# A four-stage transformer kernel on eight cores: the own delta is written by softplus in its PSUM bank and copied to SBUF, and the orders between the mixtures are written anew

## The chip, the cores and the metric
One program runs on all eight NeuronCores of one Trainium2 chip. Each core has TensorE (PE in the profile; its weight loads are PEld), VectorE (DVE), ScalarE (ACT), GpSimd (POOL) and SyncE (SP), which here only issues DMAs. The metric is the device time of the slowest core in microseconds (us); lower is better.

## The reference, cut to what matters
The input is 4 batches of 1,024 tokens of width 128. Four stages follow, each with a layernorm before and after and a residual: linear attention, a mixture of 16 experts, a selective scan, and a mixture of 8 experts. The scan stage is this, along the tokens l of a batch:

```
x = resid * rsqrt(mean(resid*resid) + eps) * norm_w
skip = x @ skip_w.T
x = silu(causal_conv4(x @ in_w.T) + conv_b)          # 256 channels e
delta = softplus(x @ Wd1.T @ Wd2_w.T + Wd2_b)
B = x @ WB.T ; C = x @ WC.T                          # 16 states n
h[l,e,n] = exp(delta[l,e] * A[e,n]) * h[l-1,e,n] + delta[l,e] * x[l,e] * B[l,n]
y[l,e] = sum_n h[l,e,n] * C[l,n]  + x * W_D
out = resid + (y * silu(skip)) @ out_w.T
```

## The kernel before, in words
Eight cores share four batches, two cores per batch. Each core computes the results of its own 512 tokens, but it also holds the 512 tokens before them (zero for the first core of a pair), so that it needs nothing from another core. In the code the earlier half is group g = 0 and the own half is g = 1. Channels stand on the 128 partitions, in two halves h = 0 and 1; 512 tokens stand along the free axis. A tile of 128x512 float32 fills one of the eight PSUM banks.

The scan stage has two parts. For the earlier half only the state at its end is needed. `suffix_sums` (L1306) makes the suffix sums of delta, and for each state n of 16 ScalarE's `power` (L949) takes an exponential of them, GpSimd's `power_product` (L663, the multiply is L670) multiplies it with delta times x of the earlier half, and VectorE's `gather` (L1314, L1324) multiplies it with the row of B and sums over the tokens into `entry`. For n of 0, 3, 6, 9 (`SUMMED`) the power stays in PSUM and VectorE's `weigh_row` (L1329, L1335) makes the product. For the own half, GpSimd's `input_product` (L673, L682) makes delta times x times the row of B, ScalarE's `decay` (L972, L981) writes exp(delta * A) to PSUM, VectorE's `scan_step` (L1339, L1350) scans, and the state times the row of C is made by VectorE (`output_product`, L1353, L1361) or, for n of 1, 4, 7, 10, 13, by GpSimd (L685, L693). TensorE spreads row n of B or C over all partitions into PSUM (`spread_B`, `spread_C`, L1665), ScalarE copies the own rows of B and five rows of C to SBUF (L990, L1000), and TensorE adds the 16 products up (`add_state`, L1675). `gate` (L1364) ends it.

`ssm_prep` exists once on each engine; its parts are steps ('sprep', g, part). In part 7 TensorE multiplies Wd2 into two PSUM banks (L1653). In part 8 ScalarE applies softplus and writes delta, `mdl`, to SBUF (L940). In part 9 VectorE makes `mdx`, delta times x (L1303 for the own half). `decay` writes to the same two banks, 3 and 5 (`S_DEC` is `S_PREP[1]`), that hold the own delta's input.

What each engine does in which order is written out by hand in `ORDER`, one list per engine; a step such as ('power', 12) or ('B', 1, 3) calls the function of that name. Each function waits on semaphores for its inputs and for buffers to come free, and its engine stands still until they are there. 'split' and 'low' prepare the weights and the hidden values of the mixtures as two parts each: ScalarE makes the first, GpSimd subtracts for the second (L702, L703, L710). ScalarE needs a table for each kind of function; `table` (L731) loads one where another is held (L734). 'warm' steps on TensorE are matmuls without use for the result.

The waits that decide the order around the change are these:

```python
# spread_B(g, n), kk = N * g + n
elif kk < N + 2:
    pe.wait_ge(MAM["half_gathered"], 2 * (kk - 1))
# input_product(n)
pool.wait_ge(MAM["delta_x_ready"], 4)
pool.wait_ge(MAM["b_copied"], n + 1)
# decay(0)
act.wait_ge(MAM["delta_ready"], 2 * GROUPS)
```

## Time and profile before
| | |
|---|---|
| median of 3 runs | 276.01 us (275.73 to 276.58) |
| the profiled execution | 274.6 us |
| its span, slowest of eight cores | 272.8 us (cores: 269.6 to 272.8) |
| PE / DVE / ACT / POOL busy | 87% / 76% / 62% / 62% of the span |
| own delta times x (L1303) | 139.06 to 142.54 us |
| first scan of the own half (L1350) | 149.06 us |
| the gate (L1372) | 200.92 us |

The profile is of one execution, on its slowest core, core 3. Times are microseconds from the first instruction. The stages on this core: attention until about 50 us, the first mixture until about 105, the scan stage until about 208, the second mixture until the end. "Busy" leaves out waits. PEclk is the clock that TensorE was granted, as a share of 2.4 GHz. In a timeline, consecutive instructions of one group are merged, so "x4" with 10.24 us is the time from the first one's start to the last one's end. The bracket behind a row gives the idle time of the engine before it and what ended it.

### The profile page before, as it was taken

The numbers are of one execution on the slowest core, as the hardware profiler recorded it, in microseconds if no ns is written. First come the engines' busy times: TensorE is split into PE (matmuls) and PEld (weight loads), VectorE is DVE, ScalarE is ACT, GpSimd is POOL, SyncE is SP. The second block draws the span as 40 slices with busy tenths as digits, with TensorE's granted clock in tenths as the row PEclk, the third lists the DMA queues.
The fourth block names the chain that finished last, engine by engine and source line by source line (L and its number), as shares of the span: only waits on it lengthen the run. The fifth ranks groups of instructions, "written<-read, shape, count | busy, mean of one in ns | idle before, by whom it ended". The sixth has DMA issues, their size and how long they took to land.

```text
span 272.7 us, 3283 instructions; the slowest of 8 cores (269.6 to 272.8 us)
## 1 busy us (share of the span) xinstructions
PE 237.2 (87%) x834; PEld 133.6 (49%) x834; DVE 208.0 (76%) x458; ACT 167.9 (62%) x351; POOL 168.2 (62%) x163
## 2 busy tenths in 40 slices
...
DMA packets 6472, 8.74 MB, mean 32 GB/s; under 512 B 2163, under 2 KB 5043, under 8 KB 6454
## 3 DMA queue, kind: packets, MB, share of 16 engines
...
q14 instruction: 11, 0.09, 0.1%
...
## 4 chain that ended last, share of the span: by engine, by line
PE 62%; ACT 10%; POOL 10%; DVE 10%; issue 6%; POOLq 0%; DVEq 0%; ACTq 0%
PE PS L1566 8%; PE PS L1675 8%; PE PS L1481 6%; PE PS L1485 6%; PE PS L1482 6%; PE PS L1405 4%; PE PS L1416 4%; POOL routed_parts L710 3%; POOL mdB L682 3%; ACT mpow L969 3%; PE PS L1665 2%; PE PS L1543 2%; DVE mdB L1324 2%; PE PS L1653 2%; DVE mh L1350 2%
## 5 line engine op out<-in xcount | busy, mean ns | idle before, releaser
L1665 PE MATMUL PS<-mparts,pickr 128*128 128x512 f32 x48 | 27.4, 636 | 19.6 <-DVE mdB L1324 10.8
L1350 DVE TENSOR_TENSOR_SCAN mh<-PS,entry,mdB 128x512 f32<-128x512 f32 x32 | 38.4, 1263 | 2.8 <-POOL mdB L682 2.8
L682 POOL TENSOR_TENSOR mdB<-mdx,ys 128x1024 f32<-128x1024 f32 x16 | 37.3, 2359 | 2.4 <-ACT ys L990 2.4
L1481 PE MATMUL PS<-z,wsplit 128*128 128x512 f32 x80 | 36.9, 461 | 0.1
L1266 DVE TENSOR_TENSOR hidden<-PS,silu 128x512 f32<-128x512 f32 x40 | 27.0, 685 | 11.1 <-ACT silu L863 4.0
L863 ACT ACTIVATE silu<-PS 128x512 f32<-128x512 f32 x40 | 23.6, 594 | 18.9 <-PE PS L1485 18.8
L1275 DVE TENSOR_TENSOR hidden<-PS,hidden 128x512 f32<-128x512 f32 x38 | 25.8, 688 | 10.7 <-PE PS L1543 10.3
L1482 PE MATMUL PS<-z,wsplit 128*128 128x512 f32 x80 | 31.6, 395 | 0.0
L1485 PE MATMUL PS<-z,wsplit 128*128 128x512 f32 x80 | 31.6, 395 | 0.0
L1675 PE MATMUL PS<-mP,ident 128*128 128x512 f32 x60 | 30.5, 655 | 0.0
L670 POOL TENSOR_TENSOR mdB<-mpow,mdx 128x1024 f32<-128x1024 f32 x12 | 28.9, 2436 | 1.9 <-ACT mpow L969 1.7
L981 ACT ACTIVATE PS<-mdl,aneg 128x512 f32<-128x512 f32 x32 | 21.9, 690 | 12.2 <-DVE mh L1350 12.1
L1665 PEld LDWEIGHTS PS<-mparts,pickr 128*128 128x128 f32 x48 | 10.7, 231 | 35.1 <-DVE mdB L1324 18.1
L572 POOL TENSOR_TENSOR vx<-mvy,eps 128x4 f32<-128x4 f32 (+1 forms) x8 | 1.6, 197 | 42.1 <-DVE mvy L1073 42.1
L703 POOL TENSOR_TENSOR wsplit<-raw,wsplit 128x256 fp32r<-128x256 f32 x31 | 22.5, 734 | 7.8 <-ACT wsplit L810 7.8
L1324 DVE SCALAR_TENSOR_TENSOR mdB<-PS,mdB 128x512 f32<-128x512 f32 x32 | 20.4, 686 | 8.0 <-POOL mdB L670 6.8
L1566 PE MATMUL PS<-hidden,raw 128*128 128x512 f32 x52 | 25.4, 596 | 0.0
L1405 PE MATMUL PS<-onesb 128*128 128x512 bf16 x89 | 22.5, 410 | 1.6 <-DVE bias L1101 1.6
L638 POOL TENSOR_TENSOR akv<-aphi,av 128x1024 f32<-128x1024 f32 x8 | 15.6, 1948 | 9.4 <-DVE aphi L1132 6.4
L1675 PEld LDWEIGHTS PS<-mP,ident 128*128 128x128 f32 x60 | 12.9, 216 | 14.7 <-issue 13.4
L734 ACT ACT_TABLE_LOAD x15 | 19.2, 1283 | 1.0 <-PEq L1793 0.7
L1481 PEld LDWEIGHTS PS<-z,wsplit 128*128 128x128 f32 x80 | 15.1, 189 | 6.9 <-issue 2.9
(190 smaller groups left out, 498.8 us busy)
## 6 DMA issues: line engine op xcount, KB each, us to landing
...
```

The costliest lines, as they stand in the source:

```text
L670: pool.tensor_tensor(mdB[:, n % 3], mpow[:, j % DECAYS], mdx[:, 0], ALU.mult)\
L682: pool.tensor_tensor(mdB[:, kk % 3], mdx[:, 1], mBs[n % 2].rearrange("p (o t) -> p o t", o=1).to_broadcast([P, 2, GW]), ALU.mult).then_inc ...
L1266: dve.tensor_tensor(buf["hidden"][:, kk % HIDDEN, :], bank(M_UP[kk % 2]), buf["silu"][:, kk % 2, :], ALU.mult)\
L1324: dve.scalar_tensor_tensor(mdB[:, n % 3, h, :], bank(S_POWER[h] if n in SUMMED else S_B[n % 2]), 1.0, mdB[:, n % 3, h, :], ALU.mult, ALU.m ...
L1350: dve.tensor_tensor_scan(mh[:, n % 3, h, :], bank(S_DEC[h]), mdB[:, kk % 3, h, :], entry[:, h, n:n + 1], ALU.mult, ALU.add).then_inc(MAM[" ...
L1405: mm(bank(k), onesb[:, :], onesb[:, :].rearrange("p (o t) -> p o t", o=1).to_broadcast([P, 4, P]), start=True, stop=True)
L1481: mm(dst, w[0], x[:, 0], start=start, stop=False)
L1482: mm(dst, w[1], x[:, 0], start=False, stop=False)
L1485: return mm(dst, w[0], x[:, 1], start=False, stop=stop)
L1566: mm(bank(M_SUM), raw[:, s, b, 2, :], buf["hidden"][:, kk % HIDDEN, :], start=(k == 0), stop=(k == B - 1)).then_inc(f["block_added"], 1)
L1665: return mm(bank(k), pickr[:, j:j + 1].to_broadcast([P, P]), mparts[:, g, :], start=True, stop=True)
L1675: r = mm(bank(S_SUM[h]), ident[:, :], mP[:, weighed_slot(n), h, :], start=False, stop=(h == 1 and n == ADDED[-2]))
```

## The change
Three functions change. ScalarE's part 8 for the own half writes softplus into the PSUM bank that it reads. A new part 9 on ScalarE copies both halves to SBUF, and it is the copy that now raises `delta_ready`. VectorE's product reads the PSUM bank in place of the SBUF copy; its wait is on `delta_ready` as before. The first decay waits for the product, since it overwrites the bank. The decays go on reading the SBUF copy.

All four lists are in a new order in places. Around the hand-over: TensorE's part 7 stands behind power row 12 in place of row 9, part 5 behind row 4 in place of row 6; ScalarE's powers 14 and 15 stand ahead of softplus; decay 0 stands behind the copy of own row 0; VectorE's part 9 stands behind gather 14 in place of gather 12. In the scan loop output 0 stands ahead of scan 1 and output 3 ahead of scan 4, rows and adds of TensorE are interleaved anew, and 'residual' of ScalarE comes earlier. GpSimd's splits 4, 5 and 6 all stand behind output 13. In the first mixture (steps with 0, 1) single steps change places on TensorE, VectorE and ScalarE; in the second, single steps of ScalarE (splits, silu, high) and of VectorE ('total', 'inverse', 'weight' ahead of product 1). No other instruction is added or removed than ScalarE's two copies.

```diff
@@ -104,29 +104,29 @@
...
-        ('split', 1, 2), ('power', 2), ('power', 3), ('power', 4), ('power', 5), ('split', 1, 3), ('sprep', 1, 4),
-        ('power', 6), ('power', 7), ('power', 8), ('power', 9), ('power', 10), ('power', 11), ('sprep', 1, 7),
-        ('sprep', 1, 6), ('power', 12), ('power', 13), ('sprep', 1, 8), ('power', 14), ('power', 15), ('decay', 0),
-        ('B', 0), ('B', 1), ('B', 2), ('decay', 1), ('split', 1, 4), ('B', 3), ('decay', 2), ('C', 1),
-        ('split', 1, 5), ('B', 4), ('decay', 3), ('decay', 4), ('B', 5), ('B', 6), ('decay', 5), ('B', 7), ('C', 4),
-        ('decay', 6), ('decay', 7), ('B', 8), ('residual',), ('B', 9), ('C', 7), ('decay', 8), ('B', 10),
-        ('decay', 9), ('decay', 10), ('B', 11), ('B', 12), ('C', 10), ('decay', 11), ('B', 13), ('decay', 12),
-        ('B', 14), ('split', 1, 6), ('B', 15), ('decay', 13), ('C', 13), ('decay', 14), ('decay', 15), ('skip',),
+        ('split', 1, 2), ('power', 2), ('split', 1, 3), ('power', 3), ('power', 4), ('power', 5), ('sprep', 1, 4),
+        ('power', 6), ('power', 7), ('power', 8), ('power', 9), ('power', 10), ('sprep', 1, 7), ('sprep', 1, 6),
+        ('power', 11), ('power', 12), ('power', 13), ('power', 14), ('power', 15), ('sprep', 1, 8), ('sprep', 1, 9),
+        ('B', 0), ('decay', 0), ('B', 1), ('C', 1), ('B', 2), ('decay', 1), ('B', 3), ('decay', 2), ('B', 4),
+        ('decay', 3), ('decay', 4), ('B', 5), ('B', 6), ('residual',), ('decay', 5), ('B', 7), ('decay', 6), ('C', 4),
+        ('B', 8), ('B', 9), ('decay', 7), ('split', 1, 4), ('C', 7), ('decay', 8), ('B', 10), ('decay', 9),
+        ('decay', 10), ('B', 11), ('split', 1, 5), ('B', 12), ('split', 1, 6), ('C', 10), ('decay', 11), ('B', 13),
+        ('decay', 12), ('B', 14), ('B', 15), ('decay', 13), ('C', 13), ('decay', 14), ('decay', 15), ('skip',),
...
@@ -152,14 +152,14 @@
...
-        ('weigh_row', 6), ('gather', 6), ('gather', 7), ('gather', 8), ('sprep', 1, 6), ('weigh_row', 9),
-        ('gather', 9), ('gather', 10), ('gather', 11), ('gather', 12), ('sprep', 1, 9), ('gather', 13),
-        ('gather', 14), ('gather', 15), ('scan', 0), ('scan', 1), ('output', 0), ('scan', 2), ('scan', 3),
-        ('output', 2), ('scan', 4), ('output', 3), ('scan', 5), ('scan', 6), ('output', 5), ('output', 6),
+        ('weigh_row', 6), ('gather', 6), ('gather', 7), ('gather', 8), ('weigh_row', 9), ('sprep', 1, 6),
+        ('gather', 9), ('gather', 10), ('gather', 11), ('gather', 12), ('gather', 13), ('gather', 14),
+        ('sprep', 1, 9), ('gather', 15), ('scan', 0), ('output', 0), ('scan', 1), ('scan', 2), ('scan', 3),
+        ('output', 2), ('output', 3), ('scan', 4), ('scan', 5), ('scan', 6), ('output', 5), ('output', 6),
...
@@ -194,21 +194,21 @@
...
-        ('B', 0, 0), ('warm', 2, 1, 2), ('warm', 3, 1, 2), ('warm', 32, 1, 2), ('B', 0, 1), ('B', 0, 2),
-        ('sprep', 1, 1), ('sprep', 1, 3), ('B', 0, 3), ('sprep', 1, 4), ('B', 0, 4), ('B', 0, 5), ('B', 0, 6),
-        ('sprep', 1, 5), ('B', 0, 7), ('B', 0, 8), ('B', 0, 9), ('sprep', 1, 7), ('B', 0, 10), ('B', 0, 11),
-        ('B', 0, 12), ('B', 0, 13), ('B', 0, 14), ('B', 0, 15), ('C', 0), ('C', 1), ('B', 1, 0), ('B', 1, 1),
-        ('B', 1, 2), ('B', 1, 3), ('B', 1, 4), ('B', 1, 5), ('C', 2), ('C', 3), ('B', 1, 6), ('add', 0), ('B', 1, 7),
-        ('B', 1, 8), ('C', 4), ('add', 2), ('add', 1), ('add', 3), ('C', 5), ('C', 6), ('C', 7), ('B', 1, 9),
-        ('B', 1, 10), ('B', 1, 11), ('add', 5), ('add', 4), ('C', 8), ('C', 9), ('B', 1, 12), ('add', 6),
-        ('B', 1, 13), ('C', 10), ('C', 11), ('add', 8), ('C', 12), ('add', 7), ('add', 9), ('B', 1, 14), ('B', 1, 15),
-        ('skip',), ('C', 13), ('add', 11), ('add', 10), ('C', 14), ('C', 15), ('add', 12), ('add', 14), ('add', 13),
-        ('add', 15), ('residual', 1), ('residual', 0), ('warm', 1, 4, 3), ('out', 1), ('out', 0), ('warm', 11, 4, 3),
+        ('down', 0, 1, 6), ('down', 0, 1, 7), ('sprep', 0, 7), ('down', 0, 1, 8), ('result', 0, 1), ('B', 0, 0),
+        ('warm', 2, 1, 2), ('warm', 3, 1, 2), ('warm', 32, 1, 2), ('B', 0, 1), ('B', 0, 2), ('sprep', 1, 1),
+        ('sprep', 1, 3), ('B', 0, 3), ('sprep', 1, 4), ('B', 0, 4), ('sprep', 1, 5), ('B', 0, 5), ('B', 0, 6),
+        ('B', 0, 7), ('B', 0, 8), ('B', 0, 9), ('B', 0, 10), ('B', 0, 11), ('B', 0, 12), ('sprep', 1, 7),
+        ('B', 0, 13), ('B', 0, 14), ('B', 0, 15), ('C', 0), ('C', 1), ('B', 1, 0), ('B', 1, 1), ('B', 1, 2),
+        ('B', 1, 3), ('B', 1, 4), ('B', 1, 5), ('C', 2), ('C', 3), ('add', 0), ('B', 1, 6), ('B', 1, 7), ('C', 4),
+        ('add', 2), ('add', 1), ('add', 3), ('C', 5), ('C', 6), ('B', 1, 8), ('B', 1, 9), ('B', 1, 10), ('C', 7),
+        ('B', 1, 11), ('C', 8), ('add', 5), ('B', 1, 12), ('C', 9), ('add', 4), ('add', 6), ('C', 10), ('add', 8),
+        ('B', 1, 13), ('C', 11), ('C', 12), ('add', 7), ('add', 9), ('B', 1, 14), ('B', 1, 15), ('skip',), ('C', 13),
+        ('C', 14), ('C', 15), ('add', 11), ('add', 10), ('add', 12), ('add', 14), ('add', 13), ('add', 15),
+        ('residual', 1), ('residual', 0), ('warm', 1, 4, 3), ('out', 1), ('out', 0), ('warm', 11, 4, 3),
...
@@ -229,14 +229,14 @@
...
-        ('residual',), ('split', 1, 0), ('split', 1, 1), ('weigh_power', 1), ('weigh_power', 2), ('weigh_power', 4),
-        ('weigh_power', 5), ('split', 1, 2), ('split', 1, 3), ('weigh_power', 7), ('weigh_power', 8),
+        ('residual',), ('split', 1, 0), ('split', 1, 1), ('weigh_power', 1), ('split', 1, 2), ('weigh_power', 2),
+        ('weigh_power', 4), ('weigh_power', 5), ('split', 1, 3), ('weigh_power', 7), ('weigh_power', 8),
-        ('output', 7), ('split', 1, 4), ('input', 11), ('input', 12), ('input', 13), ('output', 10), ('input', 14),
-        ('input', 15), ('output', 13), ('split', 1, 5), ('deviation', 2, 0, 0), ('deviation', 2, 1, 0),
-        ('deviation', 2, 0, 1), ('split', 1, 6), ('deviation', 2, 1, 1), ('prep', 1, 0, 0), ('prep', 1, 1, 0),
+        ('output', 7), ('input', 11), ('input', 12), ('input', 13), ('output', 10), ('input', 14), ('input', 15),
+        ('output', 13), ('split', 1, 4), ('split', 1, 5), ('split', 1, 6), ('deviation', 2, 0, 0),
+        ('deviation', 2, 1, 0), ('deviation', 2, 0, 1), ('deviation', 2, 1, 1), ('prep', 1, 0, 0), ('prep', 1, 1, 0),
...
@@ -423,7 +423,7 @@
             "scale_input", "scale_step", "residual_scale", "ln_ready", "ln_transposed", "lnT_copied", "conv_ready", "carry_ready", "skip_ready",
             "tap_copied", "tap_added",
             "skip_silu_ready", "x_silu_ready", "dbc_ready", "d1_copied", "bc_copied", "bc_part_ready",
-            "d2_ready", "delta_ready", "delta_x_ready", "b_spread", "b_copied", "c_spread",
+            "d2_ready", "delta_ready", "own_delta_ready", "delta_x_ready", "b_spread", "b_copied", "c_spread",
             "suffix_ready", "power_ready", "powers_weighed", "row_weighed", "half_gathered",
             "dB_ready", "decay_ready", "half_scanned", "dve_c_ready", "c_copied", "pool_c_ready", "state_added",
             "gated_ready", "last_added", "centered", "out_proj_ready", "residual_ready")}
@@ -937,8 +937,13 @@
                     table(SOFTPLUS)
                     for h in range(2):
                         act.wait_ge(MAM["d2_ready"], 2 * g + h + 1)
-                        act.activation(mdl[:, g, h, :], bank(S_PREP[g][1 - h]), ACT.Softplus, bias=bd2[:, h:h + 1])\
-                           .then_inc(MAM["delta_ready"], 1)
+                        act.activation(mdl[:, g, h, :] if g == 0 else bank(S_PREP[g][1 - h]), bank(S_PREP[g][1 - h]),
+                                       ACT.Softplus, bias=bd2[:, h:h + 1])\
+                           .then_inc(MAM["delta_ready" if g == 0 else "own_delta_ready"], 1)
+                if part == 9:
+                    for h in range(2):
+                        act.wait_ge(MAM["own_delta_ready"], h + 1)
+                        act.activation(mdl[:, 1, h, :], bank(S_PREP[g][1 - h]), ACT.Copy).then_inc(MAM["delta_ready"], 1)
 
             def skip():
                 table(SILU)
@@ -977,7 +982,7 @@
                     if due(n):
                         act.wait_ge(MAM["half_scanned"], 2 * (n - 1) + h + 1)
                     else:
-                        act.wait_ge(MAM["delta_ready"], 2 * GROUPS)
+                        act.wait_ge(MAM["delta_x_ready"], 2 * GROUPS)
                     act.activation(bank(S_DEC[h]), mdl[:, 1, h, :], ACT.Exp, scale=aneg[:, h, n:n + 1])\
                        .then_inc(MAM["decay_ready"], 1)
 
@@ -1300,7 +1305,7 @@
                             r = dve.scalar_tensor_tensor(mdx[:, g, h], mdl[:, g, h], carry[:, 0:1], mxs[:, h, :],
                                                          ALU.mult, ALU.mult)
                         else:
-                            r = dve.tensor_tensor(mdx[:, g, h], mdl[:, g, h], mxs[:, h, :], ALU.mult)
+                            r = dve.tensor_tensor(mdx[:, g, h], bank(S_PREP[g][1 - h]), mxs[:, h, :], ALU.mult)
                         r.then_inc(MAM["delta_x_ready"], 1)
 
             def suffix_sums():
```

## Rows read from the trace of the kernel before

**Rows 1.** The page: busy time by engine (share of the span); the group of the scans.
```profile
PE 237.2 (87%) x834; PEld 133.6 (49%) x834; DVE 208.0 (76%) x458; ACT 167.9 (62%) x351; POOL 168.2 (62%) x163
...
L1350 DVE TENSOR_TENSOR_SCAN mh<-PS,entry,mdB 128x512 f32<-128x512 f32 x32 | 38.4, 1263 | 2.8 <-POOL mdB L682 2.8
```

**Rows 2.** Windows: us, busy of five engines, granted clock, DMA share, GB/s.
```profile
80.00:100.00 20.00, 20.00 (x65) 10.62 (x64) 13.36 (x25) 10.88 (x18) 1.60 (x4) 1.00 0.01 1
...
134.00:140.00 6.00, 4.09 (x6) 1.36 (x5) 4.95 (x16) 5.96 (x9) 5.79 (x4) 0.50 0.00 0
...
172.00:176.00 4.00, 3.62 (x5) 1.56 (x6) 4.00 (x5) 3.27 (x6) 4.00 (x3) 0.60 0.00 0
...
190.00:202.00 12.00, 12.00 (x32) 5.64 (x31) 11.73 (x12) 6.30 (x9) 8.21 (x5) 1.00 0.01 1
220.00:240.00 20.00, 19.19 (x70) 11.78 (x69) 11.86 (x18) 9.03 (x25) 9.08 (x14) 1.00 0.20 61
```

**Rows 3.** Timeline of VectorE, 134 to 150 us: start, duration, engine, line.
```profile
135.39 0.69 DVE L1324 SCALAR_TENSOR_TENSOR mdB<-PS,mdB 128x512 f32<-128x512 f32 x1 [1.05 <-PE PS L1665]
...
139.06 3.48 DVE L1303 TENSOR_TENSOR mdx<-mdl,mxs 128x512 f32<-128x512 f32 x2
...
149.06 1.28 DVE L1350 TENSOR_TENSOR_SCAN mh<-PS,entry,mdB 128x512 f32<-128x512 f32 x1 [2.85 <-POOL mdB L682]
```

**Rows 4.** Timeline of GpSimd, 124 to 152 us.
```profile
125.00 9.30 POOL L670 TENSOR_TENSOR mdB<-mpow,mdx 128x1024 f32<-128x1024 f32 x4 [1.72 <-ACT mpow L969]
134.52 10.24 POOL L670 TENSOR_TENSOR mdB<-mpow,mdx 128x1024 f32<-128x1024 f32 x4 [0.21 <-DVE mdB L1324]
146.66 6.98 POOL L682 TENSOR_TENSOR mdB<-mdx,ys 128x1024 f32<-128x1024 f32 x3 [1.90 <-ACT ys L990]
```

**Rows 5.** Three lines of VectorE: duration in ns, least/median/most.
```profile
L1303 DVE TENSOR_TENSOR mdx<-mdl,mxs x2: 727/1778/2829, 139.1 to 139.7; 128x512 f32<-128x512 f32 x2
...
L1335 DVE TENSOR_TENSOR mdB<-PS,mdx x4: 1221/1224/1225, 108.3 to 131.8; 128x1024 f32<-128x1024 f32 x4
...
L1266 DVE TENSOR_TENSOR hidden<-PS,silu x40: 658/684/693, 49.2 to 262.2; 128x512 f32<-128x512 f32 x40
```

**Rows 6.** Timeline of TensorE, 128 to 150 us.
```profile
130.78 3.78 PE L1653 MATMUL PS<-md,wd 64*128 64x512 f32 x4 [1.23 <-ACT md L931]
134.49 1.22 PE L1665 MATMUL PS<-mparts,pickr 128*128 128x512 f32 x2
...
143.82 2.08 PE L1665 MATMUL PS<-mparts,pickr 128*128 128x512 f32 x4 [3.82 <-DVE mdB L1324]
```

**Rows 7.** Timeline of ScalarE, 126 to 150 us.
```profile
133.44 1.28 ACT L734 ACT_TABLE_LOAD   x1
134.73 1.27 ACT L940 ACTIVATE mdl<-PS,bd 128x512 f32<-128x512 f32 x2
...
145.93 0.60 ACT L990 ACTIVATE ys<-PS 128x512 f32<-128x512 f32 x1 [4.87 <-PE PS L1665]
```

**Rows 8.** Timelines of VectorE and TensorE, 172 to 183 us.
```profile
180.56 1.22 DVE L1361 TENSOR_TENSOR mP<-mh,PS 128x1024 f32<-128x1024 f32 x1 [1.00 <-PE PS L1675]
...
172.72 5.29 PE L1675 MATMUL PS<-mP,ident 128*128 128x512 f32 x8
...
178.55 1.88 PE L1675 MATMUL PS<-mP,ident 128*128 128x512 f32 x4
```

**Rows 9.** Timelines of TensorE and VectorE, 186 to 204 us.
```profile
195.44 5.39 PE L1675 MATMUL PS<-mP,ident 128*128 128x512 f32 x12
...
200.92 0.70 DVE L1372 TENSOR_TENSOR PS<-PS,mP 128x512 f32<-128x512 f32 x1 [0.16 <-PE PS L1675]
```

**Rows 10.** Timelines of GpSimd and TensorE, 200 to 211 us.
```profile
205.00 0.20 POOL L572 TENSOR_TENSOR vx<-mvy,eps 128x2 f32<-128x2 f32 x1 [6.65 <-DVE mvy L1073]
...
208.45 0.72 POOL L703 TENSOR_TENSOR wsplit<-raw,wsplit 128x256 fp32r<-128x256 f32 x1
...
204.39 6.42 PE L1405 MATMUL PS<-onesb 128*128 128x512 bf16 x29
```

More of the change, by code:

```diff
@@ L106 @@
         ('moe_result', 0, 0), ('silu', 0, 1, 2), ('silu', 0, 1, 3), ('sprep', 0, 0), ('silu', 0, 1, 4),
[L107 to L108 removed]
+        ('silu', 0, 1, 5), ('sprep', 0, 2), ('sprep', 0, 3), ('silu', 0, 1, 6), ('silu', 0, 1, 7), ('sprep', 0, 4),
+        ('silu', 0, 1, 8), ('sprep', 0, 6), ('sprep', 0, 7), ('sprep', 0, 8), ('sum', 0, 1), ('moe_result', 0, 1),
@@ L126 @@
-        ('split', 1, 19), ('high', 1, 1, 15), ('high', 1, 1, 16), ('silu', 1, 1, 18), ('split', 1, 20),
-        ('split', 1, 21), ('high', 1, 1, 17), ('silu', 1, 1, 19), ('high', 1, 1, 18), ('silu', 1, 1, 20),
-        ('high', 1, 1, 19), ('silu', 1, 1, 21), ('high', 1, 1, 20), ('high', 1, 1, 21), ('sum', 1, 0), ('sum', 1, 1),
-        ('moe_result', 1, 0), ('moe_result', 1, 1)],
+        ('split', 1, 7), ('silu', 1, 1, 5), ('silu', 1, 1, 6), ('silu', 1, 1, 7), ('split', 1, 8), ('split', 1, 9),
@@ new lines @@
+        ('split', 1, 10), ('split', 1, 11), ('silu', 1, 1, 8), ('silu', 1, 1, 9), ('high', 1, 1, 8),
+        ('silu', 1, 1, 10), ('high', 1, 1, 9), ('split', 1, 12), ('split', 1, 13), ('silu', 1, 1, 11),
+        ('split', 1, 14), ('silu', 1, 1, 12), ('high', 1, 1, 10), ('high', 1, 1, 11), ('split', 1, 15),
+        ('silu', 1, 1, 13), ('split', 1, 16), ('split', 1, 17), ('high', 1, 1, 12), ('silu', 1, 1, 14),
+        ('silu', 1, 1, 15), ('high', 1, 1, 13), ('high', 1, 1, 14), ('silu', 1, 1, 16), ('silu', 1, 1, 17),
@@ L130 @@
+        ('split', 1, 18), ('split', 1, 19), ('high', 1, 1, 15), ('high', 1, 1, 16), ('silu', 1, 1, 18),
+        ('split', 1, 20), ('split', 1, 21), ('high', 1, 1, 17), ('silu', 1, 1, 19), ('high', 1, 1, 18),
+        ('silu', 1, 1, 20), ('high', 1, 1, 19), ('silu', 1, 1, 21), ('high', 1, 1, 20), ('high', 1, 1, 21),
+        ('sum', 1, 0), ('sum', 1, 1), ('moe_result', 1, 0), ('moe_result', 1, 1)],
     'dve': [
```

23 lines of the change are left out of this document (7 added, 16 removed).

## The prediction
> **What bounds the kernel now.** I read the page first: TensorE is busy for 87% of the span, VectorE 76%, GpSimd and ScalarE 62% each [rows 1]. These are averages over stages, so I cut the span into windows [rows 2]. In the first mixture (80 to 100 us) TensorE is busy 20.00 of 20 us; in the second (220 to 240) 19.19. In between, around 140 us, its granted clock is 0.50 (the 1.2 GHz level) and it mostly waits. That is where the change sits, so next I read the wait chain and each engine's own timeline there.
>
> The hand-over from the gathers (GpSimd multiplies powers, VectorE gathers) to the scans runs as follows. VectorE's product of the own delta with x takes 3.48 us for two instructions [rows 3]: one of 0.73, one of 2.83 [rows 5]. The last three gather pairs stand behind it, 142.46 to 146.2. TensorE's spread of own B row 0 waits until gather 14 is through (144.98); it is the last of the four matmuls at 143.82 [rows 6]. ScalarE, idle for 4.87 us, copies it at 145.93 [rows 7]; GpSimd, idle for 1.90 us, starts own input 0 at 146.66 [rows 4]; VectorE, idle for 2.85 us, starts scan 0 at 149.06 [rows 3]. From gather 14's end to GpSimd's start: 1.68 us. From there to the scan: 2.40.
>
> Then VectorE scans almost without a gap, 32 scans of 1.26 us plus products [rows 1], until TensorE's closing adds, which are saturated (12.00 of 12 us, 190 to 202 [rows 2]) and end 0.16 us after VectorE is ready: the gate at 200.92 waits for them [rows 9].
>
> **The change, part by part.**
>
> *Product from PSUM.* Why was the second half 2.83 us? It started at about 139.7; four GpSimd products with both operands in SBUF run around it and take 10.24 us, where an undisturbed four take 9.30 [rows 4]. So the two engines took turns: each waited for the other's whole instruction. With one operand in PSUM no such wait shows: the PSUM row times x products lasted 1.221 to 1.225 us (four of them) while GpSimd worked, and a PSUM by SBUF product of the same shape takes 0.684 (40 of them) [rows 5]. New price: 2 x 0.65 = 1.3 us, 2.2 less, and up to 0.9 off GpSimd's train. The Trainium skill (SBUF — State Buffer, "Who interferes with whom") states that a VectorE instruction with two SBUF inputs contends with a GpSimd instruction that reads SBUF and that one with at most one SBUF input, outside two-port modes, does not; the 2.83 us row agrees.
>
> *ScalarE's copies.* Two more instructions of 0.60 us (the row copy, same shape and kinds [rows 7]). Not free by itself: the wait of the product is still on the counter that the copy raises. Their cover is worked out below.
>
> *Orders, replayed from 125 us.* GpSimd's weighed power 7 starts at 125.00 because ScalarE's power 7 ends then; nothing ahead of ScalarE changes in sum (one split against powers), so this point stays. The next products follow at 2.33 pitch [rows 4]. GpSimd's power 12 needs gather 9, which ends at 134.15 instead of 134.26: start 134.4, then 136.75, 139.1, 141.4, end 143.75 (before 144.7).
> TensorE: the Wd2 matmuls now stand behind power row 12, not 9. Row 10 is free of them, so the 1.05 us that VectorE waited at 135.39 [rows 3] goes: gather 10 ends at 135.4, row 12 goes out there, and the Wd2 matmuls run 136.05 to 139.8 (3.78 us at the half clock [rows 6]). Row 13 is queued behind them: 139.8, and gather 13 starts 0.9 later as at 134.49 to 135.39, at 140.7. It ends at 141.9, gather 14 at 143.15 (before 144.98). Now the product pair to 144.4, gather 15 to 145.65.
> ScalarE: powers 11 to 15 come before softplus; power 15 waits for GpSimd's power 12 (136.75) and ends at 138.1. Table load 1.28, softplus waits for the second Wd2 bank (139.85), ends 140.7, copies end 141.9: 1.25 us before VectorE asks for them at 143.15. That is the cover; past 1.25 us each microsecond more is a loss in full, since gather 15, input 0 and decay 0 all stand behind.
> Own row 0 may leave after gather 14: 143.15 + 1.68 = 144.85 for input 0 (delta times x ready 144.4), scan 0 at 144.85 + 2.40 = 147.25, **1.8 us earlier**.
>
> *Decay 0.* It now waits for the product (its output overwrites the bank), and stands behind the copy of row 0: 144.8 + table load 1.28 + 0.64 = 146.7 for the first half, 147.35 for the second, against scans at 147.25 and 148.4. Cover 0.5 us, cost 0. Row 1's copy stands behind it (147.4 to 148.0 against 147.09 to 147.7 before), input 1 ends at 150.35 and scan 1 is now behind output 0, at 150.75: cost 0, cover 0.4.
> The load's price is from rows: 1.28 us at 133.44 and softplus at 134.73, at once [rows 7]. The Trainium skill (ScalarE: Activation LUTs, "What ACT_TABLE_LOAD costs") gives 2.66 us for each switch, drain included; the rows show no such drain, and by it decay 0 would end 1.38 later. A rival below takes that case.
>
> *Scan loop.* VectorE work from scan 0 to the last product: 16 pairs at 2.36, 10 products at 1.12, one split pair 1.28, together 50.2 us; before it took 51.7 (149.06 to 200.76), 1.00 of the difference being the wait at 180.56 for add 6 [rows 8]. There TensorE ran add 5 and 4 at half clock: eight matmuls in 5.29 us, where four take 1.88 at full clock [rows 8]; the clock was 0.60 there after a nearly idle stretch [rows 2]. In the new order add 5 can go at 169.9 (output 6 at 169.4), after a similar idle stretch, again about 1.7 us dearer than at full clock, then row 12 (behind ScalarE's copy of row 10, 172.7), add 4, add 6 to 178.5. Output 9 would be due at 177.55, so the wait of 1.0 recurs. GpSimd keeps ahead by 0.7 to 2 us.
> Closing adds: row 15 of C waits for the C13 copy (189.9); five adds and a half follow at 1.72 each. The one the gate needs ends at 199.0, the gate starts at 199.2 against 200.92: **1.7 us** of the 1.8 arrive.
>
> *Splits 4, 5, 6 on GpSimd* move into its idle time after output 13 (6.65 us idle before, 3 x 0.69 used). Split 6 stood between two deviations (208.45, 0.72 us, [rows 10]) and held the last by 0.36. But TensorE is on its 29 warm-up matmuls (6.42 us) until 210.65, when the transposes come [rows 10]. So 0.1 of it counts; between 0 and 0.36.
>
> *First and second mixture.* TensorE's list is the same work in another order and has no gap where it was changed (80 to 100 [rows 2]); VectorE and ScalarE move taps and silu against each other by 1.3 us and the Wd2 matmuls there still find their input early. In the second, TensorE's order is untouched; it waits for 0.81 us in all of 220 to 240 [rows 2], for a split behind a load. Cost 0, bounds -0.8 and +0.5.
>
> Sum: 1.7 + 0.1 = 1.8. The profiled execution took 274.6 for a span of 272.8; it would take 272.8. The median of the runs is 276.0, 1.4 above that one, so 274.2.
>
> **Rivals.**
> *A, more: the closing chain is not the limit.* If TensorE keeps its full clock at add 5, the wait at output 9 goes too: 1.0 more, 2.8 in sum, **273.2**. For it: TensorE is busy a little more evenly. Against: the clock fell in the same place before.
> *B, no change: the gain is given back at TensorE's end.* Its closing adds are saturated; if the rows of B and C, which wait for ScalarE's copies, hold it as long as before (skip and C13 no earlier), 0.0 to 0.8 is left: **275.7**. The same result comes if the chain that leads to scan 0 is longer by 1 to 1.8 than my replay, softplus behind power 15 being the tightest place.
> *C, the table load is dear:* decay 0 first half at 146.7 + 1.38 = 148.1, scan 0 0.85 later, gain 0.95: **275.1**.
> *D, slower: TensorE stays at 1.2 GHz over the closing adds.* An add costs 3.44 there instead of 1.72. One add more at that level than before cancels the gain, two make 274.2 + 3.4 = **277.6**. For it: the replay leaves TensorE mostly idle from 165 to 169.9 and in short pieces after it. Against: it needs more than the stretch of 172 to 176 showed.
> *E, the product still takes turns with GpSimd though it reads PSUM:* it would end with GpSimd's train, near 145.1 instead of 144.4, input 0 0.3 later; gain 1.5, **274.5**. The gathers ahead of it are what moves row 0. This lies inside the forecast's range.
>
> **How the numbers follow.** The forecast with E (gain 1.2 to 2.4, 273.6 to 274.8): 0.55. A (2.4 to 3.6): 0.18. B: 0.13. C: 0.05. D: 0.09. About 0.3%, 0.8 us, is what a measurement of this kernel can tell from no change. Faster: forecast, A and C, 0.78; same: B, 0.13; slower: D, 0.09. Range: from A's end with the second mixture's 0.8 partly in it (3.4 gained, 272.6) to B's middle (0.4 gained, 275.6); what lies beyond is D and half of B.
>
> **What would show it.** Two VectorE products near 0.68 us at L1308 or so, after gather 14; no GpSimd power product above 2.4 us; Wd2 matmuls after row 12; softplus and copies done 1 us or more before the product; scan 0 some 1.8 us earlier than 149.06; a table load between copy of row 0 and decay 0 and no wait of scan 0 for decay; gate about 1.7 earlier; split 6 gone from between the deviations. I am wrong if VectorE waits for the copy, if scan 0 waits for ScalarE, or if the half clock reaches further into the adds.

## The result and the profile after

The changed kernel takes 272.7 us in the median of 11 runs (271.52 to 275.48), the kernel before 275.95 beside it (275.0 to 276.67). The ratio is 0.9907, 95% interval 0.9879 to 0.9935: faster by 2.6 us (1.8 to 3.3), where 1.8 was forecast. The two medians differ by 3.25 us, at the upper end of that interval; I go by the ratio. Ratios here leave out executions over 1.5% above the fastest of their kernel: none of these eleven, two of six in experiment 1. The profiled execution took 273.39 us for a span of 271.6.

The slowest core of this profile is core 1. After their first instruction the cores need different times to reach the scan stage (124.3 to 127.3 us after, 123.9 to 125.0 before). So I don't compare clock readings but distances from one event whose lead-up is the same in both kernels: the start of GpSimd's product with power 7, at 125.00 before [rows 4] and at 127.34 after. All times "behind power 7" below are taken from there.

The page after: busy time by engine, and the group of the scans (busy, mean ns, idle before them).
```profile
PE 238.1 (88%) x834; PEld 133.3 (49%) x834; DVE 205.5 (76%) x458; ACT 168.9 (62%) x353; POOL 167.0 (61%) x163
...
L1355 DVE TENSOR_TENSOR_SCAN mh<-PS,entry,mdB 128x512 f32<-128x512 f32 x32 | 38.3, 1263 | 1.7 <-POOL mdB L682 1.7
```
VectorE has 2.5 us less busy time and GpSimd 1.2 less; the instructions are the same in number, and the product pair alone accounts for 2.2 of the 2.5. The idle time in front of the scans is 1.7 in place of 2.8 [rows 1].

The three timelines of the hand-over after, first VectorE:
```profile
143.18 0.69 DVE L1329 SCALAR_TENSOR_TENSOR mdB<-PS,mdB 128x512 f32<-128x512 f32 x1 [2.73 <-PE PS L1670]
...
145.63 1.28 DVE L1308 TENSOR_TENSOR mdx<-PS,mxs 128x512 f32<-128x512 f32 x2
...
149.78 1.28 DVE L1355 TENSOR_TENSOR_SCAN mh<-PS,entry,mdB 128x512 f32<-128x512 f32 x1 [1.65 <-POOL mdB L682]
```
GpSimd:
```profile
127.34 18.72 POOL L670 TENSOR_TENSOR mdB<-mpow,mdx 128x1024 f32<-128x1024 f32 x8 [1.73 <-ACT mpow L974]
147.39 2.35 POOL L682 TENSOR_TENSOR mdB<-mdx,ys 128x1024 f32<-128x1024 f32 x1 [1.33 <-ACT ys L995]
150.52 2.37 POOL L682 TENSOR_TENSOR mdB<-mdx,ys 128x1024 f32<-128x1024 f32 x1 [0.77 <-ACT ys L995]
```
TensorE and ScalarE:
```profile
138.57 3.78 PE L1658 MATMUL PS<-md,wd 64*128 64x512 f32 x4
142.28 1.22 PE L1670 MATMUL PS<-mparts,pickr 128*128 128x512 f32 x2
144.54 2.08 PE L1670 MATMUL PS<-mparts,pickr 128*128 128x512 f32 x4 [1.04 <-DVE mdB L1329]
```
```profile
141.85 1.24 ACT L940 ACTIVATE PS<-PS,bd 128x512 f32<-128x512 f32 x2
143.00 1.08 ACT L946 ACTIVATE mdl<-PS 128x512 f32<-128x512 f32 x2
146.66 0.60 ACT L995 ACTIVATE ys<-PS 128x512 f32<-128x512 f32 x1 [2.57 <-PE PS L1670]
147.28 1.28 ACT L734 ACT_TABLE_LOAD   x1
148.57 1.30 ACT L986 ACTIVATE PS<-mdl,aneg 128x512 f32<-128x512 f32 x2
```
The product pair is 1.28 us in place of 3.48 [rows 3, 5]. GpSimd's eight products are one run of 18.72 us; before they took 9.30, a gap of 0.22 and 10.24 [rows 4], 19.76 in all. VectorE's long wait is now a single one of 2.73 in front of gather 13, which stands behind the Wd2 matmuls at TensorE's half clock. Input 0 starts 20.05 us behind power 7, before 21.66: **1.61 us earlier**. Scan 0 follows 2.39 behind it, before 2.40.

The scan loop and the gate after: VectorE and TensorE, 168 to 201 us.
```profile
172.03 7.15 DVE L1355 TENSOR_TENSOR_SCAN mh<-PS,entry,mdB 128x512 f32<-128x512 f32 x6
179.10 2.33 DVE L1366 TENSOR_TENSOR mP<-mh,PS 128x1024 f32<-128x1024 f32 x2
...
200.68 0.70 DVE L1377 TENSOR_TENSOR PS<-PS,mP 128x512 f32<-128x512 f32 x1 [0.27 <-PE PS L1680]
```
```profile
172.76 2.84 PE L1680 MATMUL PS<-mP,ident 128*128 128x512 f32 x4
175.84 0.73 PE L1670 MATMUL PS<-mparts,pickr 128*128 128x512 f32 x2 [0.23 <-ACT ys L995]
176.41 3.59 PE L1680 MATMUL PS<-mP,ident 128*128 128x512 f32 x8
```
No output product carries a bracket: the wait of 1.00 at output 9 [rows 8] did not come back. From scan 0 to the gate VectorE took 50.90 us; core 3 of before took 51.86. This is **1.0 us** more.

Around the second mixture, GpSimd and TensorE after:
```profile
197.93 2.09 POOL L703 TENSOR_TENSOR wsplit<-raw,wsplit 128x256 fp32r<-128x256 f32 x3
204.76 0.20 POOL L572 TENSOR_TENSOR vx<-mvy,eps 128x2 f32<-128x2 f32 x1 [4.74 <-DVE mvy L1078]
...
204.14 6.42 PE L1410 MATMUL PS<-onesb 128*128 128x512 bf16 x29
210.40 0.60 PE L1481 MATMUL PS<-ident,zm 128*128 128x128 f32 x4
```
Split 6 has left the deviations, but the warm-up matmuls last the same 6.42 us [rows 10], and the mixture's first block starts 11.87 us behind the gate, before 11.88. Windows of the two mixtures, after:
```profile
80.00:100.00 20.00, 20.00 (x70) 11.24 (x68) 14.95 (x33) 9.39 (x18) 1.60 (x4) 1.00 0.00 1
...
220.00:240.00 20.00, 20.00 (x74) 12.62 (x73) 12.41 (x19) 9.55 (x25) 10.18 (x16) 1.00 0.26 73
```
TensorE is busy without a gap in both windows. In the second one, core 3 of before had 19.19 [rows 2]; the other seven cores of before had 20.00.

The same two distances read on every core of the two profiles (single instructions; the hand-over is power 7 to input 0, the loop scan 0 to the gate):

| | hand-over | loop, by core |
|---|---|---|
| before | 21.66 on all eight | 50.8 on cores 0, 2, 4, 7; 51.9 on 3, 5; 53.1 on 1, 6 |
| after | 20.05 on all eight | 50.9 on all eight |

The loop of before has three lengths. The metric is the slowest core, so a length that strikes some cores counts more than on average. (Core 3 of before ended last, ahead of cores 1 and 6 with their longer loops, because it took 71.89 us from the gate to its end; the other seven took 70.8 to 70.9.) In the windows of before, 172 to 178 us, core 0 has a granted clock of 1.00, core 3 of 0.72, core 1 of 0.50:
```profile
172.00:178.00 6.00, 5.99 (x16) 2.64 (x14) 6.00 (x6) 4.22 (x8) 6.00 (x4) 1.00 0.00 0
...
172.00:178.00 6.00, 5.62 (x10) 2.56 (x11) 6.00 (x6) 4.65 (x8) 5.42 (x3) 0.72 0.00 0
...
172.00:178.00 6.00, 6.00 (x8) 2.81 (x9) 5.94 (x6) 4.26 (x7) 5.04 (x3) 0.50 0.00 0
```
and on core 1 VectorE waits twice in the loop, where the page, made of core 3, shows one wait (table of waits, core 1, before: in total, times, longest):
```profile
DVE mP L1361 <- issue: 1.3, 1, 1.3
DVE mP L1361 <- PE PS L1675: 1.0, 1, 1.0
```
The first wait, of 1.3 us in front of output 8, has no releaser in the profile ("issue"). TensorE's row of C for it stands behind adds 5 and 4 and goes out at 178.33; output 8 starts at 179.22. That the one waits for the other is read from these positions.

### The profile page after: what moved, and what is told of

It reads as the page before. It is cut to its first block, busy times and chain, and to the rows that moved or that the text cites. A ratio compares the mean times of both kernels' runs of the same rounds, so it can differ in the third digit from the quotient of the medians.

```text
span 271.6 us, 3285 instructions; the slowest of 8 cores (268.6 to 271.6 us)
## 1 busy us (share of the span) xinstructions
PE 238.1 (88%) x834; PEld 133.3 (49%) x834; DVE 205.5 (76%) x458; ACT 168.9 (62%) x353; POOL 167.0 (61%) x163
## 4 chain that ended last, share of the span: by engine, by line
PE 55%; DVE 15%; POOL 11%; ACT 10%; issue 7%; POOLq 0%; DVEq 0%; ACTq 0%
PE PS L1571 8%; DVE mh L1355 7%; PE PS L1486 6%; PE PS L1490 6%; PE PS L1487 6%; PE PS L1410 6%; POOL routed_parts L710 3%; PE PS L1680 3%; PE PS L1421 3%; POOL mdB L682 2%; PE PS L1548 2%; ACT mpow L974 2%; PE PS L1658 2%; PE PS L1670 2%; PE PS L1468 2%
## 5 line engine op out<-in xcount | busy, mean ns | idle before, releaser
L1670 PE MATMUL PS<-mparts,pickr 128*128 128x512 f32 x48 | 26.6, 617 | 18.7 <-DVE mdB L1329 11.9
L670 POOL TENSOR_TENSOR mdB<-mpow,mdx 128x1024 f32<-128x1024 f32 x12 | 28.0, 2370 | 1.8 <-ACT mpow L974 1.7
L1680 PE MATMUL PS<-mP,ident 128*128 128x512 f32 x60 | 27.9, 609 | 0.0
L1410 PE MATMUL PS<-onesb 128*128 128x512 bf16 x89 | 24.1, 430 | 1.6 <-DVE bias L1106 1.6
L710 POOL TENSOR_TENSOR routed_parts<-hidden,routed_parts 128x512 fp32r<-128x512 f32 x14 | 17.8, 1296 | 0.7 <-ACT routed_parts L820 0.7
```

The source lines that it names most:

```text
L670: pool.tensor_tensor(mdB[:, n % 3], mpow[:, j % DECAYS], mdx[:, 0], ALU.mult)\
L710: pool.tensor_tensor(routed_slot(j, 1), buf["hidden"][:, kth(m, g, k) % HIDDEN, :], routed_slot(j, 0).bitcast(F32), ALU.subtract).then_inc ...
L1410: mm(bank(k), onesb[:, :], onesb[:, :].rearrange("p (o t) -> p o t", o=1).to_broadcast([P, 4, P]), start=True, stop=True)
L1670: return mm(bank(k), pickr[:, j:j + 1].to_broadcast([P, P]), mparts[:, g, :], start=True, stop=True)
L1680: r = mm(bank(S_SUM[h]), ident[:, :], mP[:, weighed_slot(n), h, :], start=False, stop=(h == 1 and n == ADDED[-2]))
```

## The experiments

The time of the slowest core scatters by 1 us and more, so beside each ratio stands the span of the median core, averaged over the compared runs. It is 271.2, 271.3 and 271.1 us for the kernel before in the three groups of runs, 269.0 for the changed one in its first comparison.

**1. The code alone.** The old four orders with the three changed functions; the copies right behind softplus.
```diff
 # ORDER of before, ScalarE
-('sprep', 1, 8),
+('sprep', 1, 8), ('sprep', 1, 9),
```


> Old orders; only softplus into the bank, ScalarE's two copies right behind it, the product from PSUM. Theory 1 (the product's turn-taking with GpSimd is what cost, and either the PSUM source or the later place cures it): products 0.69 and 0.69 us; powers 14 and 15 start 1.1 us later, but input 0 comes 1.6 us earlier counted from GpSimd's weighed power 7 (20.05 us behind it, as in the changed kernel, 21.66 in the kernel before); the time falls by about 1.6 us to 274.3. Rival (the orders make the gain, the copies delay the powers): input 0 stays within 0.5 us of 21.66, time 275.5 to 276.5.

Ratio 0.99 (0.9849 to 0.995), median core 269.8. Hand-over 20.12 on all cores, loop 51.6 to 53.2: in this profile the clock fell ahead of output 9 on all eight cores (0.61 to 0.79 from 168 to 176 us). The product stands at its old place, in the middle of GpSimd's train, and takes 1.28 us (line of the product: ns, least/median/most):
```profile
L1312 DVE TENSOR_TENSOR mdx<-PS,mxs x2: 680/682/685, 138.5 to 139.1; 128x512 f32<-128x512 f32 x2
```

**2. The orders alone.** The new orders, softplus to SBUF as before, no copies, the product from SBUF.
```diff
-act.activation(mdl[:, g, h, :] if g == 0 else bank(S_PREP[g][1 - h]), ...Softplus...)
+act.activation(mdl[:, g, h, :], ...Softplus...)
-r = dve.tensor_tensor(mdx[:, g, h], bank(S_PREP[g][1 - h]), mxs[:, h, :], ALU.mult)
+r = dve.tensor_tensor(mdx[:, g, h], mdl[:, g, h], mxs[:, h, :], ALU.mult)
```


> New orders; softplus writes delta to SBUF as before, no copies, the product reads SBUF behind gather 14. Theory 1: the first half waits for the end of GpSimd's last weighed power (about 1.0 to 1.2 us instead of 0.69), input 0 20.0 to 20.4 us behind weighed power 7, time that of the changed kernel within 0.4 us (272.7 to 273.3). Rival (the PSUM source makes the gain): the product takes 3 us or more, input 0 at 21.5 or more, time 1.5 us above the changed kernel.

Ratio 0.9872 (0.9831 to 0.9913), median core 268.8, hand-over 20.05, loop 50.9 on all cores. The product is 1.58 us:
```profile
L1308 DVE TENSOR_TENSOR mdx<-mdl,mxs x2: 676/826/977, 143.3 to 144.2; 128x512 f32<-128x512 f32 x2
```
Either cure alone gives the hand-over's gain (1.54 and 1.61 of 1.61): the PSUM source takes the stall away where the product is, the order moves the product behind all but the end of GpSimd's train. They do not add up: beside the new orders, the PSUM source and its two copies bring nothing that is measured here (20.05 and 50.9 with and without them). The loop's gain belongs to the orders.

**3. The old scan loop in the changed kernel.** From scan 0 to the last add, the four lists have the order of before; output 0 stands behind scan 1 again, too.

> The changed kernel with the old order from scan 0 to the last add on all four engines. Theory A (the new loop order takes away VectorE's wait for add 6): input 0 at 20.05, but scan 0 to the gate is 50.8 us on some cores and 51.9 to 53.1 on others again; time 274.2 (1.6 below the kernel before, 1.0 above the changed one). Theory B (the loop is free of waits because it starts earlier): scan 0 to the gate 50.9 on all cores, time 273.0.

Ratio 0.9955 (0.9925 to 0.9985), median core 270.45. Hand-over 20.05; loop 51.6 on six cores and 52.5 on cores 1 and 2. These are two different waits of VectorE, both on core 1 (timeline):
```profile
150.95 2.46 DVE L1359 TENSOR_TENSOR_SCAN mh<-PS,entry,mdB 128x512 f32<-128x512 f32 x2 [0.67 <-POOL mdB L686]
...
179.95 1.22 DVE L1370 TENSOR_TENSOR mP<-mh,PS 128x1024 f32<-128x1024 f32 x1 [0.95 <-PE PS L1684]
```
The second is the wait of before, at output 9; it is there on the two cores whose clock fell (0.79 from 168 to 176 us). The first is new and strikes all eight: scan 1 waits for input 1, which waits for row 1's copy behind the table load and decay 0. So on six cores the loop is 0.7 longer than the changed kernel's for that reason alone; the forecast of 50.8 for them missed it.

**4. The new scan loop in the kernel before.** The counterpart: only that stretch is new.
```diff
 # TensorE, the middle of the stretch
-('C', 5), ('C', 6), ('C', 7), ('B', 1, 9), ('B', 1, 10), ('B', 1, 11), ('add', 5), ('add', 4), ('C', 8), ('C', 9), ('B', 1, 12), ('add', 6),
+('C', 5), ('C', 6), ('B', 1, 8), ('B', 1, 9), ('B', 1, 10), ('C', 7), ('B', 1, 11), ('C', 8), ('add', 5), ('B', 1, 12), ('C', 9), ('add', 4), ('add', 6),
```


> The kernel before with the new order of the scan loop only. Theory A: input 0 stays at 21.66, scan 0 to the gate 50.9 us on every core, time 274.9 (1.0 below the kernel before). Theory B: the spread of 50.8 to 53.1 stays, time 275.9.

Ratio 0.994 (0.9914 to 0.9966), median core 270.45, hand-over 21.67, product 3.47 us, loop 50.9 on all cores, also on the three whose clock fell (0.91 in the mean of 162 to 182 us on cores 0, 2 and 4; cores 3 and 5 of before have 0.91 there as well, with a loop of 51.9). The deeper fall of cores 1 and 6 of before (0.83) came on no core of the ten profiles with the new loop order, so how the new order would bear it is not shown. Experiments 3 and 4 agree: the order of the loop, and not the earlier start, took VectorE's wait for add 6 away.

**5. The clock in the kernel before.** Is it the clock that lengthens the old loop? Two rows are made several times over, in the stretch where TensorE idled ahead of add 5; orders and all else as before.
```diff
 # spread_B
+if g == 1 and n == 10:
+    for _ in range(6):
+        row(S_B[kk % 2], g, n)
 row(S_B[kk % 2], g, n).then_inc(MAM["b_spread"], 1)
 # spread_C
+if n == 6:
+    for _ in range(5):
+        row(S_C[n % 2], 1, N + n)
 row(S_C[n % 2], 1, N + n).then_inc(MAM["c_spread"], 1)
```


> The kernel before, its orders and code kept, but with row 6 of C made six times in place of once and row 10 of the second B seven times, so that TensorE is busy where it idled ahead of add 5 (168 to 172 us). Theory: it is the granted clock over adds 5, 4 and rows 8, 9 that makes the scan loop of before 50.8 us on some cores, 51.9 and 53.1 on others; with the clock kept at 1.00 there, all eight cores show a loop of 50.8 to 50.9, as under the new order of the loop, and the slowest core is 1 to 2 us faster: ratio near 0.994. Rival (the lower clock goes with something else on these cores, and the order itself is what lengthens the loop): the spread of 50.8 to 53.1 stays and the ratio is 1.00.

Ratio 0.9951 (0.9926 to 0.9977), median core 270.5. The granted clock is 1.00 on all eight cores from 168 to 178 us, and the loop is 50.81 to 50.84 us on all eight. TensorE on core 1, first before, where the adds 5 and 4 take 6.30 us, then in the experiment, where they take 3.60 (timelines):
```profile
172.59 6.30 PE L1675 MATMUL PS<-mP,ident 128*128 128x512 f32 x8
```
```profile
169.66 2.73 PE L1669 MATMUL PS<-mparts,pickr 128*128 128x512 f32 x10 [1.13 <-DVE mP L1365]
172.23 3.60 PE L1679 MATMUL PS<-mP,ident 128*128 128x512 f32 x8
```
Eleven matmuls of no use in the result make the old kernel faster by what the new loop order brings (0.9951 against 0.994). There are two cures here as well: keep the clock, or order the work so that nothing waits when it falls.

**6. The table load earlier.** In the changed kernel the load ahead of decay 0 goes right behind the copies.
```diff
                         act.activation(mdl[:, 1, h, :], bank(S_PREP[g][1 - h]), ACT.Copy)...
+                    table(EXP_LN)
```


> The changed kernel with the table of exponentials loaded by ScalarE right behind its two copies of delta, instead of in front of decay 0. Theory of the hand-over: in the changed kernel decay 0 runs 0.3 us ahead of what input 0 needs and is not waited for by it; the one thing that the 1.28 us of the load delays is input 1's decay (0.77 us idle of VectorE in front of input 1), and behind scan 0 GpSimd's first own output has its slack. So decay 0 starts 1.3 us earlier, input 0 stays 20.05 us behind GpSimd's weighed power 7 within 0.1, scan 0 comes 0 to 0.4 earlier, the time stays within 0.3% (ratio to before 0.991). Rival (the load stands on the path into the second mixture): input 0 or scan 0 comes 0.8 us or more earlier and the time is 0.8 us shorter than the changed kernel's, near 271.9.

Ratio 0.9899 (0.9853 to 0.9946), median core 268.8. Hand-over 20.05, loop 50.9: unchanged. Decay 0 starts behind row 0's copy at once, and GpSimd's first three inputs are without a gap (ScalarE, then GpSimd, core 1):
```profile
143.00 1.28 ACT L738 ACT_TABLE_LOAD   x1
145.54 0.60 ACT L1000 ACTIVATE ys<-PS 128x512 f32<-128x512 f32 x1 [1.26 <-PE PS L1675]
146.03 1.30 ACT L991 ACTIVATE PS<-mdl,aneg 128x512 f32<-128x512 f32 x2
```
```profile
146.27 7.03 POOL L686 TENSOR_TENSOR mdB<-mdx,ys 128x1024 f32<-128x1024 f32 x3 [1.32 <-ACT ys L1000]
```
So the load lay wholly under its cover, as the forecast had it. Part of this cover is the new place of output 0 ahead of scan 1: with the old one, in experiment 3, scan 1 waits 0.67.

**7. The cover of the copies.** Each copy is done five times; the last gives the signal.
```diff
+for k in range(4):
+    act.activation(mdl[:, 1, h, :], bank(S_PREP[g][1 - h]), ACT.Copy).then_inc(MAM["copied_once"], 1)
+    act.wait_ge(MAM["copied_once"], 4 * h + k + 1)
 act.activation(mdl[:, 1, h, :], bank(S_PREP[g][1 - h]), ACT.Copy).then_inc(MAM["delta_ready"], 1)
```


> The changed kernel with each of the two copies of delta to SBUF done five times, one behind the other, the last one giving the signal: about 0.48 us and a wait for each repeat, 4 to 5 us more ahead of input 0 on ScalarE. Theory: in the changed kernel the copies end about 1.5 us before VectorE comes to the product and do not set input 0; what stands behind them (the load of the table and decay 0, input 0 needs it) has a cover of only 0.3 to 0.5 us before it sets input 0. So input 0 moves by the added ScalarE time less this cover where the power-15 exponential is not late: with 4.3 us added input 0 comes 2 to 4 us later (at 22 to 24 us behind weighed power 7 in place of 20.05) and the time is 2 to 4 us longer; the product with x, which reads the PSUM bank, stays where it is (18.3 us behind weighed power 7) because it does not wait for the copies. Rival (the copies are waited for by the product or are on the path already): the product moves by the full added time too.

Ratio 1.0003 (0.9975 to 1.0031), median core 271.3: 2.3 to 2.6 us more than the changed kernel. The copies end 21.8 us behind power 7 in place of 16.7, 5.0 later, and input 0 starts 22.58 behind it in place of 20.05, 2.5 later. So 2.5 us was covered. The product's halves, though, wait for the copies:
```profile
142.84 0.69 DVE L1316 TENSOR_TENSOR mdx<-PS,mxs 128x512 f32<-128x512 f32 x1 [0.45 <-ACT mdl L954]
145.85 0.69 DVE L1316 TENSOR_TENSOR mdx<-PS,mxs 128x512 f32<-128x512 f32 x1 [2.32 <-ACT mdl L954]
```
My expectation had forgotten what the prediction had right: the product reads PSUM but waits on `delta_ready`, which the copy raises. Its other half, that the time grows by 2 to 4 us since most of the copies' time was hidden, held; the rival had the product move by the full added time, and its halves moved by 0.5 and 2.9.

**8. TensorE kept awake ahead of the Wd2 matmuls.** In the changed kernel, spare matmuls behind rows 6 to 11.
```diff
-('B', 0, 7), ('B', 0, 8), ('B', 0, 9), ('B', 0, 10), ('B', 0, 11), ('B', 0, 12),
+('warm', 6, 1, 2), ('B', 0, 7), ('warm', 8, 1, 2), ('B', 0, 8), ('warm', 7, 1, 2), ('B', 0, 9), ('warm', 7, 1, 2), ('B', 0, 10), ('warm', 11, 1, 2), ('B', 0, 11), ('warm', 2, 1, 2), ('B', 0, 12),
```


> The changed kernel with spare matmuls of two-row tiles on TensorE behind rows 6 to 11 of the first mixture's B (6, 8, 7, 7, 11 and 2 of them), so that the engine is not idle ahead of the projection to delta. Theory of the hand-over: what sets input 0 in the changed kernel is TensorE's chain at its 1.2 GHz level (projection 3.7 us, row 13, then gather 13). With the granted clock at 1.00 there the projection takes 1.8 us, row 13 and gather 13 come 1.5 us or more earlier, and then GpSimd's products bound gather 14: input 0 about 19.0 us behind weighed power 7 in place of 20.05, the time about 1.0 us shorter (near 271.7). Rival 1 (the clock stays at 0.50 there): the spare matmuls only delay the rows, input 0 is 0 to 1 us later and the time 0.5 us or more longer. Rival 2 (GpSimd's products, not TensorE, set gather 13 already): the projection is shorter, input 0 stays at 20.0, the time is unchanged.

Ratio 0.991 (0.9884 to 0.9937), median core 268.25. From 134 to 142 us the granted clock is 0.97 on core 1, where the changed kernel has 0.50. The Wd2 matmuls take 1.98 us in place of 3.78, and the hand-over is 19.43, 0.62 shorter and not the 1.0 expected. The next thing that is late is GpSimd (TensorE, then VectorE, core 1):
```profile
137.83 1.98 PE L1663 MATMUL PS<-md,wd 64*128 64x512 f32 x4
139.74 0.82 PE L1675 MATMUL PS<-mparts,pickr 128*128 128x512 f32 x2
```
```profile
141.03 0.69 DVE L1334 SCALAR_TENSOR_TENSOR mdB<-PS,mdB 128x512 f32<-128x512 f32 x1 [1.02 <-POOL mdB L675]
...
143.34 0.69 DVE L1334 SCALAR_TENSOR_TENSOR mdB<-PS,mdB 128x512 f32<-128x512 f32 x1 [1.00 <-POOL mdB L675]
```
Gather 13 and gather 14 each wait for GpSimd's product, a train of eight at 2.34 us each that nothing here shortens.

**9. Spare matmuls and the early load together**, in two groups of runs.

> Both edits, the spare matmuls and the early table load, in the changed kernel. If VectorE's chain gather 14, product, row 0's copy is the path once TensorE is fast, decay 0 is then the next thing to be late: with the early load input 0 is 19.0 us behind weighed power 7 and nothing stands in front of input 1, so the time is 0 to 0.8 us shorter than with the spare matmuls alone (271.0 to 271.7). If the clock is not raised by the spare matmuls, the result is that of the spare matmuls alone, 0.5 us or more longer than the changed kernel.

> The changed kernel with the spare matmuls and the early load of the table, once more, beside the changed kernel on the same chip: input 0 at 19.43 us in place of 20.05 behind GpSimd's weighed power 7, loop 50.9, so 0.6 us (0.2%) under the changed kernel: ratio to before near 0.989. If the medians differ by less than 0.3 us, the 0.6 us of the trace is not told by the times.

Ratios 0.9893 (0.9855 to 0.993) and 0.9891 (0.9848 to 0.9933), medians 271.86 and 272.74, median core 268.25 and 268.3. Hand-over 19.43 (once 19.35 on one core) and not the 19.0 expected, loop 50.9. The earlier load adds nothing to the spare matmuls. Beside the second group the changed kernel ran again:

> The changed kernel itself, unchanged, as a direct neighbour of the others of this call: hand-over 20.05 us (input 0 behind GpSimd's weighed power 7), scan loop 50.9 us on all cores, ratio to before 0.991 within 0.003.

It came to 272.41 us, ratio 0.9901 (0.9866 to 0.9937), median core 268.7. By the trace the version with spare matmuls is 0.6 us faster, by the median core 0.4; the time of the slowest core does not tell them apart.

**10. Spare matmuls without the copies.** As 8, with softplus to SBUF and the product from SBUF as in 2.

> The changed orders with the spare matmuls of the run before (TensorE at 2.4 GHz over the projection to delta), but with softplus written to SBUF, no copies, and VectorE's product reading SBUF. The product is 1.58 us for its two halves in place of 1.28 there. If the product is on the path once TensorE is quick (gather 14, product, row 0's copy), input 0 stands 19.4 to 19.7 us behind GpSimd's weighed power 7, so the copies and the PSUM source are worth 0 to 0.3 us and the time is that of the changed kernel less 0.3 to 0.6. Rival (ScalarE's two copies, 1.1 us, were on the path): input 0 stands at 19.1 us or less, and leaving the copies out is worth more than they are.

Ratio 0.9901 (0.9863 to 0.9938), median core 268.8. The hand-over is 19.95, outside the 19.4 to 19.7 expected, and the rival (below 19.1) is wrong by more. The product takes 2.20 us:
```profile
L1309 DVE TENSOR_TENSOR mdx<-mdl,mxs x2: 679/1138/1598, 142.0 to 143.5; 128x512 f32<-128x512 f32 x2
```
GpSimd's train beside it (core 1):
```profile
133.76 9.31 POOL L675 TENSOR_TENSOR mdB<-mpow,mdx 128x1024 f32<-128x1024 f32 x4
144.31 2.36 POOL L687 TENSOR_TENSOR mdB<-mdx,ys 128x1024 f32<-128x1024 f32 x1 [1.23 <-DVE mdx L1309]
```
The first half starts at 142.03 and ends 1.60 later, at 143.63: 0.56 behind GpSimd's end at 143.07. In experiment 2 it likewise ended 0.55 behind GpSimd's. With a quick TensorE the product comes earlier and meets GpSimd again; there the PSUM source is worth 0.52 us of hand-over (19.95 against 19.43), while at the half clock it was worth nothing (experiment 2). The medians, 272.38 and 272.45 us, do not show the 0.52.

## Why the prediction was right, and where it was not

The time, 272.7 us, is 1.5 below the forecast and 0.1 above the lower end of the range. The replay of the hand-over deserves credit for about 1.6 us of the gain; the rest came in the loop, where the text had none, and it is the size of rival A, which was given 0.18. The single steps:

**Product from PSUM: held.** Forecast 2 x 0.65, measured 1.28 (rival E gave more). GpSimd's train: forecast 18.75 us, measured 18.72. Experiments 1, 4 and 10 show the cause: same place, beside the same train, 1.28 from PSUM, 3.47 from SBUF. The Trainium skill (SBUF — State Buffer, "Who interferes with whom") has a VectorE instruction with two inputs in SBUF contend with a GpSimd instruction that reads SBUF, and one with at most one such input, outside two-port modes, not. The two halves in experiment 1 (0.68 each) and the 1.60 in experiment 10 agree.

**The replayed hand-over: right in kind, 0.2 too large.** The terms, us behind power 7: Wd2 11.05 forecast, 11.23 measured; gather 13 at 15.70 and 15.84; product 18.15 and 18.29; input 0 19.85 and 20.05. So the difference is there from the Wd2 matmuls on: 1.6 in place of 1.8 arrived. The replay took the two cures together and did not price them apart; experiments 1 and 2 show that each alone brings nearly all of it.

**Copies under cover: held.** They end at 16.9 forecast, 16.74 measured; the product comes 1.55 behind them (forecast 1.25). Past the cover the text had a loss in full from 1.25 us on; this bound was half of the real one: by experiment 7 input 0 feels them only after 2.5. The last copy is asked for by the product's second half, 0.6 later, and it is row 0's copy that releases input 0, 0.4 behind the product's end.

**Decay 0 and the load: held.** 21.7 forecast for the end of its first half, 21.92 measured, scan 0 at 22.44. The load is 1.28 us at 147.28 and the exponential starts at 148.57, at once; experiment 6 moves it and nothing changes. For scan 1 the text had put cost 0 on the new place of output 0; experiment 3 shows what that place covers, 0.67. Rival C is out. The Trainium skill (ScalarE: Activation LUTs, "What ACT_TABLE_LOAD costs") gives 2.66 us with the drain; the trace has 1.29 from the load's start to the next activation, and the measurement decides.

**The wait of 1.0 at output 9: this step failed.** The text said "the wait of 1.0 recurs". It does not. Rival A's size (1.0 more) came true, though not by rival A's reason (a full clock at add 5) alone. I priced adds 5, 4 and 6 as if the half clock lasted through two of them: add 6 at 31.25 us behind scan 0, output 9 due at 30.3. On core 1 after, the clock did fall (0.66 in 172 to 176) but took one add only (2.84 us in place of 1.88), rows of B and C stand between the adds, and add 6 was through at 30.2 (176.41 + 3.59, less 149.78), just ahead of output 9 at about 30.4 (the second of the pair at 179.10). On the other seven cores of this profile the clock stayed at 1.00 from 162 to 182 us, as rival A had it. Experiments 3 and 4 show that the order does this, experiment 5 that the old order has no wait either if the clock stays up. VectorE's own work was priced 0.4 too low beside it: its last product ends 50.6 behind scan 0 and not 50.2.

**What I did not see: the other cores.** I read core 3, with a loop of 51.9. On cores 1 and 6 it was 53.1, so the slowest core had 2.2 us to gain in the loop. Hand-over and loop on core 3 sum to 1.61 + 0.96 = 2.57 us; the ratio gives 0.0093 x 275.95 = 2.57. That they meet so closely is partly luck: cores with nothing to gain in the loop and cores with 2.2 share in the slowest, and core 3 was the slowest only by its 1.1 us more behind the gate. The wait of 0.81 us in the second mixture that the text read and bounded was on core 3 alone.

**Split 6: 0 in place of 0.1.** It left the path of the deviations, and the block starts at the same distance from the gate. **Mixtures: 0**, as said: from VectorE's first product in the first mixture to power 7 it is 75.7 to 75.8 us on every core before and after; from the gate to the end 70.8 to 71.3 after, and 70.8 to 70.9 before but for core 3. **Rivals B and D** did not come: the gate's wait is 0.27 us, and the closing adds run at clock 1.00. The cores' 3 us of difference up to power 7 arise ahead of the first mixture; that this is the largest part of the scatter is not shown, no run here tests it.
